# One decoder layer on 8 cores: loads reordered on one queue, first normalization and last tile of the second feed-forward layer in halves

## The edit

The table `col` moves from GpSimd's queue to ScalarE's, where it is issued first; both tiles of x and all weights go through SyncE's queue in the order x0, x1, wk0, wq0, mask0, wq1, wk1, wv, then as before; ScalarE's queue keeps only `col` and `bv_row`. The leading matmuls are 19. The first normalization, its turn and the first products wait for halves of 128 columns. For tile 1 the second feed-forward layer is written as two halves of 128 columns in two banks; its last two blocks come first for half 0, then for half 1, and each half is added and stored by itself, half 0 through ScalarE's queue. In the diff, further calls `second_layer(0, k)` that only get `(0,)`, and `second_layer(1, 0)` to `(1, 2)` that only get `(0, 1)`, are left out.

```diff
--- before.py
+++ after.py
@@ -49,7 +49,7 @@
 
 SUB_ON_SCALAR = (2, 6, 10, 14)
 
-WARM_UP = 23
+WARM_UP = 19
 
 
 def build(nc, x, ctxT, mask, wqT, wkT, wvT, woT, wgT, w1T, w2T, cols, rows, eye, select, out):
@@ -113,7 +113,8 @@
         tt_bank = [[score_bank[0], score_bank[1]], [turn_bank[0], turn_bank[1]]]
         f1_bank = [[score_bank[2], score_bank[3], score_bank[1], score_bank[2]],
                    [score_bank[3], av_bank, score_bank[1], score_bank[2]]]
-        f2_bank = [score_bank[0], turn_bank[0]]
+
+        f2_bank = [[score_bank[0][:, 0:D]], [turn_bank[0][:, 0:P], sum_bank[:, 0:P]]]
 
         def halves(t):
             return t[:, :].rearrange("p (h c) -> p h c", h=2)
@@ -165,11 +166,15 @@
 
         @block.sync
         def _(sp):
-            wk_t = wkT.rearrange("(k p) n -> p k n", p=P)
+            wk_t, wq_t = (w.rearrange("(k p) n -> p k n", p=P) for w in (wkT, wqT))
             sp.dma_start(x_in[:, 0, :], x_t[:, 0, :]).then_inc(x_loaded[0], 16)
+            sp.dma_start(x_in[:, 1, :], x_t[:, 1, :]).then_inc(x_loaded[1], 16)
             sp.dma_start(wk[:, :, 0:P], wk_t[:, :, 0:P]).then_inc(wk_loaded[0], 16)
+            sp.dma_start(wq[:, :, 0:P], wq_t[:, :, 0:P]).then_inc(wq_loaded[0], 16)
+            sp.dma_start(mask_in[:, 0, :], mask_t[:, 0, :]).then_inc(mask_loaded[0], 16)
+            sp.dma_start(wq[:, :, P:D], wq_t[:, :, P:D]).then_inc(wq_loaded[1], 16)
             sp.dma_start(wk[:, :, P:D], wk_t[:, :, P:D]).then_inc(wk_loaded[1], 16)
-            sp.dma_start(mask_in[:, 0, :], mask_t[:, 0, :]).then_inc(mask_loaded[0], 16)
+            sp.dma_start(wv[:, :, :], wvT.rearrange("(k p) n -> p k n", p=P)).then_inc(wv_loaded, 16)
             sp.dma_start(ctx[:, :, :], ctxT.rearrange("(p k) n -> p k n", k=NK)).then_inc(ctx_loaded, 16)
             sp.dma_start(wg[:, :, :], wgT.rearrange("(p k) n -> p k n", k=NK)).then_inc(wg_loaded, 16)
             sp.dma_start(mask_in[:, 1, :], mask_t[:, 1, :]).then_inc(mask_loaded[1], 16)
@@ -178,10 +183,11 @@
             sp.dma_start(late_rows[:, :, :],
                          rows[R_BO:R_B2 + 1, :].unsqueeze(0).to_broadcast([P, 3, D])).then_inc(late_rows_loaded, 16)
             sp.dma_start(w2[:, :, :], w2T.rearrange("(k p) n -> p k n", p=P)).then_inc(w2_loaded, 16)
-            for t in range(NT):
-                sp.wait_ge(y_done, t + 1)
-                sp.dma_start(out_t[:, t, :], y[:, t, :]).then_inc(y_stored, 16)
-            sp.wait_ge(y_stored, 16 * NT)
+            sp.wait_ge(y_done, 1)
+            sp.dma_start(out_t[:, 0, :], y[:, 0, :]).then_inc(y_stored, 16)
+            sp.wait_ge(y_done, 3)
+            sp.dma_start(out_t[:, 1, P:D], y[:, 1, P:D]).then_inc(y_stored, 16)
+            sp.wait_ge(y_stored, 16 * 3)
 
 
         @block.tensor
@@ -193,10 +199,9 @@
             def turn_x(t):
                 if t == 0:
                     pe.wait_ge(ident_done, 1)
-                pe.wait_ge(xhat_done, t + 1)
                 for k in range(NK):
-                    last = pe.transpose(xt_bank[t][k][:, 0:P], xhat[:, t, k * P:(k + 1) * P], ident[:, :])
-                last.then_inc(xt_turned, 1)
+                    pe.wait_ge(xhat_done, t * NK + k + 1)
+                    pe.transpose(xt_bank[t][k][:, 0:P], xhat[:, t, k * P:(k + 1) * P], ident[:, :]).then_inc(xt_turned, 1)
 
             def project(dst, w, m, columns):
                 for k in range(NK):
@@ -212,8 +217,9 @@
                 if t == 0:
                     pe.wait_ge(wk_loaded[0], 16)
                 pe.wait_ge(xt0_done, t + 1)
+                pe.matmul(k_bank[:, of_tile(t)], wk[:, 0, 0:P], xT[:, 0, of_tile(t)], start=True, stop=False)
                 pe.wait_ge(xt1_done, t + 1)
-                last = project(k_bank[:, of_tile(t)], wk, 0, of_tile(t))
+                last = pe.matmul(k_bank[:, of_tile(t)], wk[:, 1, 0:P], xT[:, 1, of_tile(t)], start=False, stop=True)
                 if t == 1:
                     last.then_inc(k_ready, 1)
 
@@ -346,13 +352,16 @@
                                          tT[:, t, k, :], start=k == 0, stop=k == NK - 1)
                 last.then_inc(f1_ready, 1)
 
-            def second_layer(t, k):
+            def second_layer(t, k, parts):
                 if t == 0 and k == 0:
                     pe.wait_ge(w2_loaded, 16)
                 wait_hidden(t, k)
-                last = pe.matmul(f2_bank[t][:, 0:D], hid[:, t, k, :], w2[:, k, :], start=k == 0, stop=k == NF - 1)
-                if k == NF - 1:
-                    last.then_inc(f2_ready, 1)
+                wide = D // len(f2_bank[t])
+                for c in parts:
+                    last = pe.matmul(f2_bank[t][c], hid[:, t, k, :], w2[:, k, c * wide:(c + 1) * wide], start=k == 0,
+                                     stop=k == NF - 1)
+                    if k == NF - 1:
+                        last.then_inc(f2_ready, 1)
 
             keep_warm(WARM_UP)
             turn_x(0)
@@ -406,37 +415,39 @@
             apply_v(3, 0)
             apply_v(3, 1)
             first_layer(0, 2)
-            second_layer(0, 0)
+            second_layer(0, 0, (0,))
             project_outputs(1, 0)
             project_outputs(1, 1)
...
             first_layer(1, 2)
-            second_layer(1, 3)
+            second_layer(1, 3, (0, 1))
             first_layer(1, 3)
-            second_layer(1, 4)
-            second_layer(1, 5)
-            second_layer(1, 6)
-            second_layer(1, 7)
+            second_layer(1, 4, (0, 1))
+            second_layer(1, 5, (0, 1))
+            second_layer(1, 6, (0,))
+            second_layer(1, 7, (0,))
+            second_layer(1, 6, (1,))
+            second_layer(1, 7, (1,))
 
 
         @block.scalar
         def _(act):
             def copy_xt(t):
                 act.wait_ge(cols_loaded, 16)
-                act.wait_ge(xt_turned, t + 1)
+                act.wait_ge(xt_turned, t * NK + 1)
                 act.activation(xT[:, 0, of_tile(t)], xt_bank[t][0][:, 0:P], ACT.Identity, scale=column(C_G1, 0),
                                bias=column(C_BE1, 0)).then_inc(xt0_done, 1)
 
@@ -483,12 +494,8 @@
                         act.activation(hid[:, t, m, :], f1_bank[t][u][:, half * P:(half + 1) * P], ACT.Relu,
                                        bias=column(C_B1, m)).then_inc(hid_done_s, 1)
 
-            wq_t = wqT.rearrange("(k p) n -> p k n", p=P)
-            act.dma_start(x_in[:, 1, :], x_t[:, 1, :]).then_inc(x_loaded[1], 16)
+            act.dma_start(col[:, :], cols).then_inc(cols_loaded, 16)
             act.activation(table_out[:, :], ones[:, 0:1], ACT.Exp)
-            act.dma_start(wq[:, :, 0:P], wq_t[:, :, 0:P]).then_inc(wq_loaded[0], 16)
-            act.dma_start(wq[:, :, P:D], wq_t[:, :, P:D]).then_inc(wq_loaded[1], 16)
-            act.dma_start(wv[:, :, :], wvT.rearrange("(k p) n -> p k n", p=P)).then_inc(wv_loaded, 16)
             act.dma_start(bv_row[:, :], rows[R_BV:R_BV + 1, :].to_broadcast([P, D])).then_inc(bv_loaded, 16)
             copy_xt(0)
             copy_xt(1)
@@ -526,6 +533,8 @@
             relu(1, 1)
             relu(1, 2)
             relu(1, 3)
+            act.wait_ge(y_done, 2)
+            act.dma_start(out_t[:, 1, 0:P], y[:, 1, 0:P]).then_inc(y_stored, 16)
 
 
         @block.vector
@@ -538,8 +547,9 @@
 
             def first_normalize(t):
                 dve.wait_ge(rstd1_done, t + 1)
-                dve.tensor_scalar(xhat[:, t, :], x_in[:, t, :], mv1[:, t, 0:1], rstd1[:, t:t + 1], ALU.subtract,
-                                  ALU.mult).then_inc(xhat_done, 1)
+                for k in range(NK):
+                    dve.tensor_scalar(xhat[:, t, k * P:(k + 1) * P], x_in[:, t, k * P:(k + 1) * P], mv1[:, t, 0:1],
+                                      rstd1[:, t:t + 1], ALU.subtract, ALU.mult).then_inc(xhat_done, 1)
 
             def second_normalize(t):
                 dve.wait_ge(rstd2_done, t + 1)
@@ -569,7 +579,7 @@
 
             def copy_xt(t):
                 dve.wait_ge(cols_loaded, 16)
-                dve.wait_ge(xt_turned, t + 1)
+                dve.wait_ge(xt_turned, t * NK + 2)
                 dve.tensor_scalar(xT[:, 1, of_tile(t)], xt_bank[t][1][:, 0:P], column(C_G1, 1), column(C_BE1, 1),
                                   ALU.mult, ALU.add).then_inc(xt1_done, 1)
 
@@ -649,10 +659,12 @@
                         dve.tensor_scalar(hid[:, t, m, :], f1_bank[t][u][:, half * P:(half + 1) * P],
                                           column(C_B1, m), 0.0, ALU.add, ALU.max).then_inc(hid_done_v, 1)
 
-            def add_result(t):
-                dve.wait_ge(f2_ready, t + 1)
+            def add_result(t, c):
+                wide = D // len(f2_bank[t])
+                part = slice(c * wide, (c + 1) * wide)
+                dve.wait_ge(f2_ready, t + c + 1)
                 dve.wait_ge(t2_b2_done, t + 1)
-                dve.tensor_tensor(y[:, t, :], f2_bank[t][:, 0:D], t2_b2[:, t, :], ALU.add).then_inc(y_done, 1)
```

(33 more changed lines are left out.)

## What the kernel has to compute

```python
def _layer_norm(x, g, b):                      # eps = 1e-5
    m = jnp.mean(x, axis=-1, keepdims=True)
    v = jnp.mean((x - m) ** 2, axis=-1, keepdims=True)
    return (x - m) * jax.lax.rsqrt(v + EPS) * g + b

def _self_attn(x, mask, Wq, bq, Wk, bk, Wv, bv, Wo, bo):
    q = (x @ Wq.T + bq).reshape(b, s, H, HD)   # k and v alike
    ...
    score = jnp.einsum('bshd,bthd->bhst', q, k) / math.sqrt(HD)
    score = score + (1.0 - mask[:, None, :, :]) * -1000000000.0
    p = jax.nn.softmax(score, axis=-1)
    o = jnp.einsum('bhst,bthd->bshd', p, v).reshape(b, s, d)
    return o @ Wo.T + bo

tgt1 = _layer_norm(tgt, g1, be1)
tgt = tgt + _self_attn(tgt1, mask, Wq, bq, Wk, bk, Wv, bv, Wo, bo)
tgt = tgt + (memory @ Wg.T + bg)
tgt1 = _layer_norm(tgt, g2, be2)
ff = jax.nn.relu(tgt1 @ W1.T + b1) @ W2.T + b2
return tgt + ff
```

## Baseline

| what | value |
|---|---|
| time, median of 3 runs | 53.36 us (52.9 to 58.71) |
| profiled execution, its own time | 53.11 us |
| span of its slowest core (all cores) | 51.3 us (50.3 to 51.3) |
| mean granted TensorE clock of the cores | 0.999 to 1.0 |
| TensorE matmul busy | 45.8 us (89%), 433 instructions |
| VectorE / ScalarE / GpSimd busy | 26.1 / 21.9 / 19.8 us |
| chain that ended last, by engine | PE 79%, DMA 12%, issue 2%, DVE 2%, ACT 1% |
| loads from HBM | 4.73 MB |

### One profiled run, no edit

How to read it: one execution, slowest core, us unless ns; L and a number is a source line. 1 busy time by engine, 2 the same in 40 slices (tenths; PEclk the granted TensorE clock), 3 DMA queues, 4 the chain that set the end, 5 groups by cost and what they waited for, 6 DMA issues and landing times.

```text
span 51.3 us, 1181 instructions; the slowest of 8 cores (50.3 to 51.3 us)
## 1 busy us (share of the span) xinstructions
PE 45.8 (89%) x433; PEld 38.0 (74%) x433; DVE 26.1 (51%) x119; ACT 21.9 (43%) x49; POOL 19.8 (39%) x30
## 2 busy tenths in 40 slices
PE   3998609899999999999999999999999999999900
PEld 3665409778877987886887786998999899999600
DVE  1127542529934993996999676105554212502230
ACT  0900042504983868669008868771404123222000
POOL 1855200005980697599899845000004500000000
PEclk9999999999999999999999999999999999999999
DMA  0365899998999989400000000000000000020002
GB/s 0 93 188 139 166 274 354 169 165 151 355 299 326 295 247 333 145 5 0 13 0 0 0 0 0 6 13 0 0 0 0 0 0 0 0 102 0 0 0 102
DMA packets 4421, 5.06 MB, mean 99 GB/s; under 512 B 304, under 2 KB 3776, under 8 KB 4416
## 3 DMA queue, kind: packets, MB, share of 16 engines
q1 hardware_dynamic: 3280, 4.20, 28.3%
q10 hardware_dynamic: 1104, 0.79, 7.1%
q0 software_dynamic: 32, 0.01, 0.3%
HBM read 4.73 MB, written 0.26 MB: 97 GB/s over the span
## 4 chain that ended last, share of the span: by engine, by line
PE 79%; DMA 12%; issue 2%; DVE 2%; ACT 1%; POOLq 0%
PE turn_bank L274 15%; PE score_bank L345 13%; DMA col<-in_cols 12%; PE score_bank L254 9%; PE av_bank L286 8%; PE turn_bank L353 7%; PE score_bank L353 7%; PE turn_bank L203 5%; PE sum_bank L298 4%; PE sum_bank L307 3%; PE av_bank L238 3%; PE sum_bank L203 2%; PE av_bank L345 2%; DVE k_all L583 1%; ACT xT L440 1%
## 5 line engine op out<-in xcount | busy, mean ns | idle before, releaser
L729 POOL TENSOR_TENSOR masked<-masked,top 128x512 f32<-128x512 f32 x12 | 12.3, 1040 | 9.7 <-DVE top L601 9.6
L601 DVE CUSTOM_DVE_ANT_0 masked<-score_bank,mask_bias 128x256 f32<-128x256 f32 x32 | 11.4, 418 | 3.2 <-PE score_bank L254 2.4
L471 ACT ACTIVATE probsT<-turn_bank 128x512 f32<-128x512 f32 x16 | 8.8, 590 | 5.4 <-PE turn_bank L274 5.4
L274 PE MATMUL turn_bank<-ident,masked 128*128 128x128 f32 x64 | 8.9, 277 | 0.0
L274 PEld LDWEIGHTS turn_bank<-ident,masked 128*128 128x128 f32 x64 | 7.2, 141 | 2.0 <-issue 1.0
L345 PE MATMUL score_bank<-tT,w 128*128 128x128 f32 x56 | 7.4, 279 | 0.0
L345 PEld LDWEIGHTS score_bank<-tT,w 128*128 128x128 f32 x56 | 7.0, 191 | 0.6 <-issue 0.2
L483 ACT ACTIVATE hid<-score_bank,col 128x128 f32<-128x128 f32 x11 | 3.6, 365 | 8.1 <-PE score_bank L345 8.1
L724 POOL TENSOR_TENSOR rstd<-mv,minus_half 128x1 f32<-128x1 f32 x4 | 2.2, 552 | 8.7 <-DVE mv L537 8.7
L191 PE MATMUL av_bank<-const-bfloat16-1.0 128*128 128x256 bf16 x25 | 4.5, 351 | 0.8 <-PEq L815 0.8
L254 PE MATMUL score_bank<-k_all,q_own 32*128 32x256 f32 x64 | 4.8, 400 | 0.2 <-DVE k_all L583 0.2
(11 more groups left out here) (67 smaller groups left out, 53.0 us busy)
## 6 DMA issues: line engine op xcount, KB each, us to landing
w<-in_W1T SPq DMA_DIRECT2D x1, 1024.0 KB, 13.0
w<-in_W2T SPq DMA_DIRECT2D x1, 1024.0 KB, 15.5
late_rows<-in_rows SPq DMA_DIRECT2D x1, 384.0 KB, 13.9
wk<-in_WkT SPq DMA_DIRECT2D x2, 128.0 KB, 5.3
wq<-in_WqT ACTq DMA_DIRECT2D x2, 128.0 KB, 6.0
mask_in<-in_mask SPq DMA_DIRECT2D x2, 128.0 KB, 8.0
wv<-in_WvT ACTq DMA_DIRECT2D x1, 256.0 KB, 6.6
ctx<-in_ctxT SPq DMA_DIRECT2D x1, 256.0 KB, 7.3
```

The lines of the kernel that those rows point to most:

```text
L274: last = pe.transpose(dst[:, j, k, :], masked[:, i % RING, j, k * P:(k + 1) * P], ident[:, :])
L471: act.activation(probsT[:, i % RING, :, :, :], src, ACT.Exp, scale=sign / ROOT).then_inc(exp_done, 1)
L601: dve.tensor_tensor_reduce(masked[:, ring, j, :], halves(score_bank[i % STRIPS])[:, j, :], mask_bias[:, t, :], 1.0, LOWEST, ALU.add, ALU.m ...
L729: pool.tensor_tensor(masked[:, ring, :, :], masked[:, ring, :, :], top[:, ring, :].unsqueeze(2).to_broadcast([P, DUO, S]), ALU.subtract).t ...
```

## Expected

TensorE, nearly gapless from 7.74 to 48.78 us, was taken to bound the kernel. Terms -1.3 (earlier start), -0.2 (end) and +0.1 (split matmuls) sum to -1.4, from 53.1 to 51.7 us, range 51.0 to 52.8.

## Timing with the edit

Run time went up by 5.5%.

The kernel takes 56.19 us (median of 5 executions, 55.76 to 56.71) where the kernel before takes 53.36: ratio 1.055, 95% interval 1.048 to 1.062, slower. The forecast was 51.7 us. Medians in this document are over all executions, while a ratio uses only those that count as undisturbed and is left out where they are too few.

The account below looks back on a forecast made before the run.

Parts of the forecast that it names:

- `col` stops mattering: Ahead of TensorE's work: `col`, issued near 0.75 us on ScalarE's queue, lands at 3.8 us instead of 7.16.
- The normalization starts at 4.98 us as before: Before the copies of xT: the first normalization piece starts at 4.98 us, takes about 0.3 instead of 0.47, and releases them.
- The first half of wk takes 5.3 us from an issue at 1.6, so the first keys begin near 6.5: Start of the projections: with wk0 taking 5.3 us from 1.6, first keys start near 6.5 us instead of 7.74.
- the way to slower: Loads: one queue at three quarters pace lands wk0 near 8.7 us, keys 1 us later, 54.3 us; slower at 0.06.
- Fewer leading matmuls change nothing on the path: TensorE's start: fewer matmuls ahead of the first keys change nothing on the path; no term in the sum.
- The gain of 1.3 us ahead of the chain: Before TensorE's gapless work: an earlier start of the first keys saves 1.1 to 1.4 us, entered as -1.3.
- The gapless chain moves with the first keys: TensorE's work from the first keys on: it moves forward by the same 1.1 to 1.4 us.
- the split matmuls cost under 0.1 us: Second feed-forward layer of tile 1: matmuls split in halves keep the total columns, cost under 0.1 us, entered as +0.1.
- the tail gives 0.2: Kernel's end: last addition half as wide, half the tile stored ahead; 0.2 us less of 0.42 + 1.7.

## Review

### Why the prediction was wrong

The main cause of the measured 5.5% is the place of one broadcast load. When x1, wq and wv left ScalarE's queue, `bv_row` moved up from last (issued at 2.74 us) to second (1.25 us). It reads one row of 1 KB 128 times, and while it does so the DMA engines of the profiled core move 41 GB/s. With `bv_row` alone moved back behind wv, and all loads still on one queue, the kernel took 54.21 us where before took 53.81, instead of 56.19 where before took 53.36 on another chip. With `bv_row` alone moved up in the kernel before, that one rose from 53.81 to 57.83 us. With 128 different rows read in its place, the load took 2.9 to 4.0 us and not 5.7 to 7.0, and the kernel 54.52 us where before took 53.31. The late loads cost twice: the first keys, the products of x with the first half of wk, begin later (median of the eight cores 8.8 us against 6.9), and TensorE, which stood still before them, does its projections at half pace, so that the stage from these keys to the first turned scores takes 8.2 us in the median and not 6.9.

Point by point:

- **`col` stops mattering: right.** It was forecast to land at 3.8 us; it lands at 3.1 to 3.3, 2.4 to 2.5 us after its issue, and is off the chain.
- **The normalization starts at 4.98 us as before: wrong.** It starts at 5.68 on the slowest core and at 7.79 on the latest. VectorE's order puts the statistics of tile 1 ahead of the normalization of tile 0, so x1 gates everything. It was there by 4.1 us on every profiled core of before; now it lands at 5.1 to 7.2 us. The forecast moved x1 to second place on a queue and took its landing as given. On four of the eight cores this alone set the start of the first keys.
- **The first half of wk takes 5.3 us from an issue at 1.6, so the first keys begin near 6.5: mis-sized, and the failed term of the sum.** This load took 6.3 to 7.7 us, 7.12 on the slowest core, where the keys waited for it; they begin at 8.13 to 9.55 us. The 5.3 us was misread as well: it is the median of both halves of wk, of which the first took 4.5 us on that core and 3.1 to 4.5 over the cores. The forecast had named a landing after 7.1 us as the way to slower, at 54.3 us (54.0 by its own terms: 53.1 + 1.0 - 0.2 + 0.1), with the reason that one queue moves the loads more slowly. That reason fell: with `bv_row` alone behind wv the one queue brought this load in 3.3 to 4.3 us, and with wq and wv on a second queue and `bv_row` last it took 4.4 to 7.6. That the keys came 1.07 us late on the slowest core, near the 1 us of this rival, is luck; it left out the clock, which cost twice as much there.
- **Fewer leading matmuls change nothing on the path: true of the path, but the clock was left out.** On the slowest core the stage from the first keys to the first turned scores took 9.03 us and not 6.88, as the granted clock was a half until near 14 us. What opens the hole is the late loads: with `bv_row` moved up in the kernel before, which has 23 leading matmuls, the mean clock was 0.97 or less on 37 of 40 cores, and with `bv_row` late and 19 on 1 of 32. The 19 may leave less margin: alone in the kernel before they went with half pace on two of eight cores, at a cost of 1.33 us on one that began its keys at the same time, but the kernel's time (54.08 us where before took 53.51) does not settle it. With 35 leading matmuls and 8 more ahead of the keys the kernel after kept its pace and still took 55.88 us where before took 53.81; the added matmuls have a cost of their own, so this does not divide the loss. The Trainium skill, "TensorE: Matmul & The Clock Gate", Part 1, says that the throttled state is the default and activity lifts it; the trace agrees, with a granted clock of 0.5 behind a standstill of 1.68 us on the slowest core and of 1.00 again from near 14 us, TensorE having worked without a gap since 8.81.
- **The gain of 1.3 us ahead of the chain: too large even without the broadcast.** It was read from the slowest core, where `col` came at 7.16 us. Over the eight cores of before the keys began at 6.63 to 7.74, median 6.93; with `bv_row` late at 5.85 to 7.04, median 6.2. That is 0.7 us less, and the median core span fell by 0.6, from 50.7 to 50.1. The time is that of the slowest core, and in each of the four executions with `bv_row` late one core at least had a span of 51.7 us or more, so the time did not follow. In the profiled one that core had a late x1 and a pause of TensorE of 1.24 us in mid-kernel; the others have no trace.
- **The gapless chain moves with the first keys, the split matmuls cost under 0.1 us, and the tail gives 0.2: right only behind the projections.** The stage up to the first turned scores did not move as a block, as said above. From there to the last addition it is 34.31 us against 34.18 on the slowest cores, 0.13 more, and behind the start of the last addition 2.25 against 2.5.

What is not shown: why TensorE pauses 0.4 to 1.6 us near 24 us on single cores, three of the 16 profiled with `bv_row` late and one of the eight with 128 different rows, and on none of the others. The traces hold a likely answer that no run tested. The queue that the page calls q8 instruction moves three packets of 16 KB; with 24 matmuls more it moves four, so it seems to bring TensorE's instructions. On the four cores with a pause its first packet starts 8.6 to 9.6 us after the first turned scores, later than on any of the other 76 profiled cores of all kernels, and each pause ends 1.3 to 1.5 us after that packet (packet done at 24.38, work again at 25.74; 23.90 and 25.36; 23.00 and 24.39; 23.61 and 24.86). Open is also why the one-row load is slow: the row is read 128 times, and it lies elsewhere in HBM than the 128 rows that were put in its place. Whether the kernel with `bv_row` late and 23 leading matmuls is truly faster than before is not settled either.

### What to carry to other kernels

When loads leave a queue, look at those that stay: they move up, and what was harmless in last place may now run beside the first loads. A broadcast of one HBM row over 128 partitions took twice as long here as the same bytes from 128 rows (5.7 to 7.0 us against 2.9 to 4.0) and held up the loads beside it, so it belongs behind all that the first stage needs, whichever queue it is on. Read an expected gain on all cores rather than on the slowest, and check in the engine's own order which landing gates the first tile.

### What the runs showed of the hardware

- Reading one 1 KB row 128 times took 5.7 to 7.0 us, 128 different rows 2.9 to 4.0, in packets of the same number and size (4677 in both kernels), from the same queue and at the same moment, but from another tensor. The slow load went with late landings on other queues: x1 and wk0 on SyncE's, and in the kernel before with `bv_row` early also `col` on GpSimd's (6.8 to 8.5 us, 4.1 to 5.9 before). The Trainium skill, "DMA: Bandwidth & Descriptors", section "Issuing engines are not separate DMA queues", says that DMAs of all issuing engines run on the same 16 DMA engines and interleave; the trace agrees: `bv_row` on ScalarE's queue delayed x1 and wk0 on SyncE's, and all 16 engines together moved 41 GB/s from 4.5 to 6.0 us, inside its flight.
- The granted clock in the records can miss a slow stretch. Core 4 of the kernel after is listed with a mean of 1.000, and yet its first products run at half pace, 0.43 us from pair to pair; all eight of its profiled cores began their projections so, and four have a mean of 0.97 or less:

```profile
core 4: 54.2 us, clock 1.000
```

```profile
9.55 0.63 PE L220 MATMUL turn_bank<-xT,wk 128*128 128x128 f32 x2
9.98 0.63 PE L222 MATMUL turn_bank<-xT,wk 128*128 128x128 f32 x2
```

  So the spacing of equal matmuls shows here what the mean does not.
- A load of 128 rows of 80 bytes ahead of x1 on the same queue went with later landings of x1: 3.1 to 4.7 us from the issue, against 2.9 to 3.3 when x1 was first. No run isolates this.
- On four of 80 profiled cores TensorE stood still for 0.44 to 1.55 us near 24 us, and these are the four on which the first 16 KB packet of the queue q8 instruction started latest, 8.57 to 9.59 us after the first turned scores (at most 8.55 on the others). That the large loads hold this packet up is likely, since it came while they were still in flight; no run moved them to test it.
